# Adding the expert results with 28 tokens on a partition, by way of a copy of the residual in device memory

## The chip, the cores and the metric

The kernel runs on one core of one Trainium2 chip. The metric is the device time of one execution in microseconds. Here PE stands for TensorE, DVE for VectorE, ACT for ScalarE, POOL for GpSimd and SP for SyncE, as in the profile.

## The reference

A gated cross-attention block and a gated feed-forward block, over 32 sequences of 112 tokens of width 256, all float32. Cut to what matters:

```
x = x + tanh(g_xattn) * xattn(layernorm(x), ctx, ctx)     # 375 context rows, relu instead of softmax
x = x + tanh(g_ffn) * ffn(layernorm(x))
ffn(hs) = hs + 0.3 * moe(mla(hs))
mla: 16 heads, 8 wide; o = softmax(q k / sqrt 8) v; out projection
moe: router softmax, top 2 of 8 experts, each 256 -> 512 (gelu) -> 256, weighted sum
```

Each of the 3,584 tokens therefore ends as a residual part (everything but the experts), plus two expert rows of 256 numbers.

## The kernel before

Each engine has a program of its own; they meet at semaphores. There are three stages.

**Stage 1** (to about 535 us) is a software pipeline over the 32 sequences. A sequence lies with its 112 tokens on 112 partitions. At its end POOL writes the residual part of a sequence to `xb[112, 32, 256]` (L1283, semaphore `s_base`), where it stays in SBUF to the end of the kernel, and scatters each token's attention row twice to `rows_d` in device memory, sorted by expert (L1303). DVE then works out a table: which expert and which rows each of 63 tiles of 128 rows has.

**Stage 2** (about 560 to 763 us) walks over the 63 tiles. SP's queue does two things for a tile: `load_tile(t)` brings 128 rows of `rows_d` into a ring of eight `xt` buffers (L481), and `stage_expert(t)` copies the first matrix of the tile's expert, 256 KB, from one place of SBUF to a ring of four, `w1s` (L473). SP issues them in order: after the first eight tiles `load_tile(t)` waits until the results of tile t-8 have been scattered (L478, L479, `s_ysc`), and then comes `stage_expert(t-3)`. PE transposes `xt` (L806), multiplies by the staged matrix (L799), ACT applies gelu with four instructions (L944), PE multiplies by the second matrix (L812) one tile later, DVE adds the bias and weights the rows (L1221, L1226), and POOL scatters them with an indirect DMA to `y_d` (L1320). `y_d` has 2 x 3,584 rows of 1 KB; the two rows of a token are neighbours.

**Stage 3** is the tail: once all of `y_d` has landed, SP loads it in 16 pieces of two sequences, 448 KB each, 112 partitions, in runs of 2 KB, into four buffers in turn (L504). DVE adds the two expert rows of each token to `xb` (L1234, L1236), and ACT's queue stores the two sequences to the output in runs of 1 KB (L951). A load waits until the buffer's former contents have been added (L503).

Of the kernel before, what the change touches and what calls it, by code (L numbers as in the profile page):

```python
# [8 lines left out]
F32 = mybir.dt.float32  # L9
# [6 lines left out]
B, S, D = 32, 112, 256  # L16
# [9 lines left out]
T = B * S  # L26
# [5 lines left out]
XR = 8  # L32
WR = 4
EPS = 1e-5


C_ID = 0
# [28 lines left out]
def flamingo_block(nc, A, out):  # L66
# [15 lines left out]
    with ExitStack() as ctx:  # L82
        def sb(name, shape, dt=F32):
            return ctx.enter_context(nc.sbuf_tensor(name, shape, dt))
# [4 lines left out]
        def sem(name):  # L89
            return ctx.enter_context(nc.semaphore(name))  # L90

        rows_d = nc.dram_tensor("rows_d", (E * CAP, ROW), F32, kind="Internal").ap()
        y_d = nc.dram_tensor("y_d", (2 * T, D), F32, kind="Internal").ap()


# [27 lines left out]
        w1 = sb("w1", [128, E, DC, F])  # L123
        w2 = sb("w2", [128, E, FC, D])
# [15 lines left out]
        desc = con[0:S, C_DESC:C_DESC + E]  # L140


        xb = sb("xb", [S, B, D])
        ctx_in = sb("ctx_in", [128, 2, DC, S2])
        ctx_hi = sb("ctx_hi", [128, 2, DC, S2E], F32R)
        ctx_lo = sb("ctx_lo", [128, 2, DC, S2E], F32R)
# [70 lines left out]
        free1 = pT_all[:].rearrange("p a h s -> p (a h s)")  # L217
        free3 = kpT[:].rearrange("p a c s -> p (a c s)")
        free2 = vp_all[:].rearrange("p a c n -> p (a c n)")
# [20 lines left out]
        yb = free2[:, 0:2 * D].rearrange("p (a n) -> p a n", a=2)  # L240
        yt = free2[:, 2 * D:4 * D].rearrange("p (a n) -> p a n", a=2)

        yin = [free2[0:S, 0:4 * D], free3[0:S, 0:4 * D], free1[0:S, 0:4 * D], free1[0:S, 4 * D:8 * D]]


        sc4 = pb("sc4", [128, SH, 512])
# [51 lines left out]
        s_base = sem("s_base")  # L298
# [64 lines left out]
        s_tr = sem("s_tr")  # L363
        s_trv = sem("s_trv")
        s_y1 = sem("s_y1")
        s_yin = [sem("s_yin0"), sem("s_yin1"), sem("s_yin2"), sem("s_yin3")]
        s_ysum = sem("s_ysum")
        s_out_d = sem("s_out_d")
        s_started = sem("s_started")

        def pos(n):

            return max(n, 0) if isinstance(n, int) else n
# [30 lines left out]
        def tile_pipeline(eng, tiles):  # L404

            live = lambda t: 0 <= t < NT
            hi = XR + (NT - XR - 1) // XR * XR
            for t in range(-1, XR):
                tiles(t, t % XR, live)
            with eng.Fori(XR, hi - XR + 1, XR) as t:  # L410
                for k in range(XR):
                    tiles(t + k, k, lambda t: True)
            for t in range(hi, NT + 1):
                tiles(t, t % XR, live)
# [5 lines left out]
        def _(sp):  # L420
# [78 lines left out]

            for u in range(2):  # L500
                sp.wait_ge(s_ysc[u], 16 * ((NT + 1 - u) // 2))
            for g in range(B // 2):
                sp.wait_ge(s_ysum, pos(g - 3))  # L503
                nc.sync.dma_start(yin[g % 4].rearrange("p (b n) -> p b n", b=2),  # L504
                                  y_d[4 * S * g:4 * S * (g + 1), :].rearrange("(b p w) n -> p b (w n)", b=2, w=2))\
                    .then_inc(s_yin[g % 4], 16)
            sp.wait_ge(s_out_d, 16 * (B // 2))


        @block.tensor  # L510
# [309 lines left out]
        def _(act):  # L820
# [112 lines left out]
            act.wait_ge(s_table, 2)  # L933
            act.wait_ge(s_bias, 6)

            def tiles(t, par, live):
                v = par % 2
                if live(t):
                    e = act.value_load(table_e[0:1, t:t + 1] if isinstance(t, int) else table_e[0:1, bass.ds(t, 1)],
                                       min_val=0, max_val=E - 1)  # L940
                    act.wait_ge(s_h1, t + 1)
                    act.wait_ge(s_h2, pos(t - 1))
                    for f in range(FC):
                        last = a(hT[:, v, f, :], pa[:, v, f * TILE:(f + 1) * TILE], ACT.Gelu,  # L944
                                 bias=b1T[:, bass.ds(e, 1), f:f + 1].rearrange("p o f -> p (o f)"))
                    last.then_inc(s_hT_sb, 1)

            tile_pipeline(act, tiles)
            for g in range(B // 2):
                act.wait_ge(s_ysum, g + 1)  # L950
                nc.scalar.dma_start(out[2 * g:2 * g + 2].rearrange("b p n -> p b n"), xb[:, 2 * g:2 * g + 2, :])\  # L951
                    .then_inc(s_out_d, 16)


        @block.vector
        def _(dve):
# [5 lines left out]
            v.memset(zrow[:], 0.0).then_inc(s_setup, 1)  # L962
            v.memset(eps[:], EPS).then_inc(s_early, 1)
            v.memset(half[:], -0.5).then_inc(s_early, 1)
# [262 lines left out]

            tile_pipeline(dve, tiles)

            for g in range(B // 2):  # L1230
                yv = yin[g % 4].rearrange("p (b n) -> p b n", b=2)
                x = xb[:, 2 * g:2 * g + 2, :]
                dve.wait_ge(s_yin[g % 4], 16 * (g // 4 + 1))
                v.tensor_tensor(x, x, yv[:, :, 0:D], ALU.add).then_inc(s_y1, 1)  # L1234
                dve.wait_ge(s_y1, g + 1)
                v.tensor_tensor(x, x, yv[:, :, D:2 * D], ALU.add).then_inc(s_ysum, 1)  # L1236
# [128 lines left out]
```

## Time and profile before

| | |
|---|---|
| time, median of 3 runs | 801.23 us (801.2 to 801.88) |
| the profiled execution: time / span | 803.11 / 800.9 us |
| busy: PE, DVE, ACT, POOL | 85%, 59%, 55%, 38% |
| DMA, mean over the span | 89 GB/s |
| stage 1, start of stage 2, stage 2, tail (span) | 0 to 546, 546 to 561, 561 to 763, 763 to 801 us |

The profile is of a single execution; its span runs from the first to the last instruction, and some 2 us of its time lie around it. Idle time of an engine is put down to what released it. "SPq" and "ACTq" are the DMA issues of SyncE and ScalarE; the DMA share is the mean busy share of 16 DMA engines, and it can read a little over 1 because the packets of an engine overlap.

### The profile page before, as it was taken

The numbers are of one execution on the slowest core, as the hardware profiler recorded it, in microseconds if no ns is written. First come the engines' busy times: TensorE is split into PE (matmuls) and PEld (weight loads), VectorE is DVE, ScalarE is ACT, GpSimd is POOL, SyncE is SP. The second block draws the span as 40 slices with busy tenths as digits, with TensorE's granted clock in tenths as the row PEclk, the third lists the DMA queues.
The fourth block names the chain that finished last, engine by engine and source line by source line (L and its number), as shares of the span: only waits on it lengthen the run. The fifth ranks groups of instructions, "written<-read, shape, count | busy, mean of one in ns | idle before, by whom it ended". The sixth has DMA issues, their size and how long they took to land.

```text
span 800.9 us, 19853 instructions
## 1 busy us (share of the span) xinstructions
PE 684.8 (85%) x5701; PEld 588.6 (73%) x5702; DVE 474.7 (59%) x1551; ACT 441.6 (55%) x1160; POOL 306.0 (38%) x451
## 2 busy tenths in 40 slices
PE   2899999999999999999999999683899999999900
PEld 2888888888888888878878886441777787878800
DVE  4267787777777777777777776542233333333356
ACT  2477877777767777776777775431433333333300
POOL 2243454454454445545545443121122332332300
PEclk9999999999999999999999999767899999999965
DMA  5365311111110110111111100002344434344379
GB/s 168 130 211 182 123 51 32 37 55 31 37 56 31 37 55 31 36 44 42 34 34 55 31 18 8 6 13 58 129 141 138 151 138 140 134 148 142 122 233 317
DMA packets 50883, 71.65 MB, mean 89 GB/s; under 512 B 7588, under 2 KB 29986, under 8 KB 50722
## 3 DMA queue, kind: packets, MB, share of 16 engines
q1 hardware_dynamic: 34866, 46.27, 18.0%
q10 hardware_dynamic: 10912, 13.90, 5.1%
q0 software_dynamic: 5072, 11.08, 4.2%
q8 instruction: 16, 0.26, 0.1%
q14 instruction: 17, 0.14, 0.1%
HBM read 39.43 MB, written 16.19 MB: 69 GB/s over the span
## 4 chain that ended last, share of the span: by engine, by line
PE 68%; DMA 12%; issue 6%; ACT 5%; SPq 4%; DVE 3%; ACTq 0%; POOL 0%; POOLq 0%; DVEq 0%
PE pa L559 9%; PE sc L812 6%; PE pm L693 6%; PE pm L724 5%; DMA w<-w 5%; PE pm L519 4%; DMA y_d<-vp,kpT 4%; PE pm L701 4%; PE sc L650 4%; PE pa L745 3%; PE pa L799 3%; PE sc L536 3%; DMA pT<-y_d 3%; PE pa L623 3%; PE pa L625 3%
## 5 line engine op out<-in xcount | busy, mean ns | idle before, releaser
L944 ACT ACTIVATE pT<-pa,b1T 128x128 f32<-128x128 f32 x252 | 71.7, 368 | 122.6 <-PE pa L799 122.6
L812 PE MATMUL sc<-w,pT 128*128 x504 | 122.4, 386 | 1.2 <-issue 0.5
L1320 POOL DMA_INDIRECT y_d<-vp,kpT x63 | 61.6, 978 | 158.8 <-DVE vp L1226 154.7
L812 PEld LDWEIGHTS sc<-w,pT 128*128 128x128 f32 x504 | 90.7, 190 | 16.2 <-issue 4.1
L1221 DVE TENSOR_TENSOR vp<-sc,b 128x256 f32<-128x256 f32 x63 | 26.8, 425 | 102.8 <-PE sc L812 102.8
L799 PEld LDWEIGHTS pa<-pT,w 128*128 128x128 f32 x504 | 64.8, 195 | 30.9 <-issue 18.4
L1303 POOL DMA_INDIRECT rows_d<-row,slots x64 | 63.4, 991 | 58.9 <-issue 37.3
L799 PE MATMUL pa<-pT,w 128*128 128x128 f32 x504 | 70.9, 285 | 17.3 <-DMA w<-w 16.9
L1013 DVE TENSOR_REDUCE mx<-sc 112x8 f32<-112x896 f32 x64 | 69.4, 1084 | 5.4 <-PE sc L536 5.3
L1020 DVE TENSOR_TENSOR pT<-sc,mx 112x896 f32<-112x896 f32 x64 | 69.9, 1092 | 3.3
L650 PE MATMUL sc<-con,pT 112*112 112x112 f32 x512 | 61.9, 265 | 2.5 <-ACT pT L852 2.5
L1276 POOL TENSOR_TENSOR ctx_lo<-ctx_in,ctx_hi 128x750 fp32r<-128x750 f32 x32 | 53.0, 1658 | 14.9 <-DVE wv_lo L976 9.6
L650 PEld LDWEIGHTS sc<-con,pT 112*112 112x112 f32 x512 | 54.0, 137 | 3.2 <-ACT pT L852 3.1
L1307 POOL TENSOR_TENSOR vare<-mv,eps 112x1 f32<-112x1 f32 x32 | 6.1, 189 | 130.2 <-DVE mv L1146 130.2
L623 PE MATMUL pa<-wv_hi,ctx_hi 128*125 128x256 f32 x192 | 54.0, 281 | 0.0
L625 PE MATMUL pa<-wv_hi,ctx_lo 128*125 128x256 f32 x192 | 54.0, 281 | 0.0
L624 PE MATMUL pa<-wv_lo,ctx_hi 128*125 128x256 f32 x192 | 53.7, 280 | 0.0
L693 PE MATMUL pm<-qpT,kpT 128*125 128x112 f32 x384 | 49.3, 278 | 0.8 <-ACT qpT L864 0.8
L724 PE MATMUL pm<-vp,lgT 125*112 125x256 f32 x192 | 46.8, 380 | 0.4 <-DVE lgT L1079 0.4
L693 PEld LDWEIGHTS pm<-qpT,kpT 128*125 128x125 f32 x384 | 44.5, 189 | 0.9 <-ACT qpT L864 0.9
L1217 DVE COPY pT<-pm 128x128 f32<-128x128 f32 x63 | 18.4, 292 | 39.1 <-PE pm L806 38.3
L904 ACT ACTIVATE kx_hi<-k_hi,con 128x112 fp32r<-128x112 f32 x128 | 39.2, 394 | 0.0
(188 smaller groups left out, 1659.6 us busy)
## 6 DMA issues: line engine op xcount, KB each, us to landing
w<-w SPq DMA_DIRECT2D x63, 256.0 KB, 2.4
ctx_in<-in_ctx SPq DMA_DIRECT2D x32, 375.0 KB, 3.2
w<-in_w ACTq DMA_DIRECT2D x4, 2048.0 KB, 10.6
kpT<-rows_d SPq DMA_DIRECT2D x63, 65.0 KB, 1.9
xs<-in_x SPq DMA_DIRECT2D x32, 112.0 KB, 2.0
pT<-y_d SPq DMA_DIRECT2D x8, 448.0 KB, 6.1
out<-xb ACTq DMA_DIRECT2D x16, 224.0 KB, 6.0
vp<-y_d SPq DMA_DIRECT2D x4, 448.0 KB, 5.6
```

Source lines behind the costliest of these rows:

```text
L559: last = mm(pa[:, m, 0:S2E], w[:, d, m * 128:(m + 1) * 128], x[:, u(0), d, :], start=start and d == 0, stop=stop and d == DC - 1)
L623: mm(o, ctx_hi[:, u(0), d, c * KP:(c + 1) * KP], wv_hi[:, d, :], start=False, stop=False)
L625: return mm(o, ctx_lo[:, u(0), d, c * KP:(c + 1) * KP], wv_hi[:, d, :], start=False, stop=d == DC - 1)
L650: last = nc.tensor.transpose(sc4[0:S, 2 * half_ + h // SH, (h % SH) * S:(h % SH + 1) * S], probs[:, 8 * half_ + h, :], ident[0:S, 0:S])
L693: last = mm(pm[1][0:KP, c * S:(c + 1) * S], kpT[:, u(0), d, c * KP:(c + 1) * KP], qpT[:, u(0), d, :], start=d == 0, stop=d == DC - 1)
L724: last = mm(pm[1][0:S, 0:D], lgT[:, u(0), c, :], vp[:, u(0), c, :], start=c == 0, stop=c == KC - 1)
L799: last = mm(pa[:, v, f * TILE:(f + 1) * TILE], w1s[:, k, f * 128:(f + 1) * 128], xtT[:, v, :], start=True, stop=True)
L812: last = mm(pt[:, v1, 0:D], hT[:, v1, f, :], w2[:, bass.ds(e, 1), f, :].rearrange("p o f -> p (o f)"), start=f == 0, stop=f == FC - 1)
L944: last = a(hT[:, v, f, :], pa[:, v, f * TILE:(f + 1) * TILE], ACT.Gelu, bias=b1T[:, bass.ds(e, 1), f:f + 1].rearrange("p o f -> p (o f)"))
L1013: v.tensor_reduce(mx[:, u(2), 8 * half_:8 * half_ + 8], sc4[0:S, g, 0:SH * S].rearrange("p g (j t) -> p g j t", j=SH), AX.X, ALU.max).then ...
L1020: return v.tensor_tensor(probs[:, 8 * half_:8 * half_ + 8, :].rearrange("p (g j) t -> p g j t", g=2), sc4[0:S, g, 0:SH * S].rearrange("p g ...
L1303: g.indirect_dma_start(rows_d[:, :], bass.IndirectOffsetOnAxis(ap=slots[:, w, k:k + 1], axis=0), row[:, w, k, :], None).then_inc(s_scat[w] ...
```

## The change

At the end of stage 1, before its first gelu, ACT's queue stores `xb` (3.67 MB) to a new tensor `base_d` in device memory with four DMAs in runs of 1 KB. Ahead of the gelu of tile 7 it waits until that has landed and issues four DMAs that load it back into the same SBUF bytes, now on 128 partitions with 28 neighbouring tokens on each, in runs of 7 KB. The tail is cut by tokens of a partition: seven loads of four tokens on each of 128 partitions, in runs of 8 KB, 1 MB each, into places of `w1` and `w2` that have no further use, so that none of them waits; seven pairs of additions; and seven stores in runs of 4 KB, 512 KB each.

```
+        base_d = nc.dram_tensor("base_d", (T, D), F32, kind="Internal").ap()
...
-        xb = sb("xb", [S, B, D])
+        xb_all = sb("xb", [128, B * D])
+        xb = xb_all[0:S, :].rearrange("p (b n) -> p b n", b=B)
+        xt_rows = xb_all[:, 0:TOK * D].rearrange("p (k n) -> p k n", k=TOK)
...
+        yin = [(w1_flat if g < 4 else w2_flat)[:, 2048 * (g % 4):2048 * (g % 4 + 1)] for g in range(TOK // GRP)]
...
-            for g in range(B // 2):
-                sp.wait_ge(s_ysum, pos(g - 3))
-                nc.sync.dma_start(yin[g % 4].rearrange("p (b n) -> p b n", b=2),
-                                  y_d[4 * S * g:4 * S * (g + 1), :].rearrange("(b p w) n -> p b (w n)", b=2, w=2))\
-                    .then_inc(s_yin[g % 4], 16)
+            for g in range(TOK // GRP):
+                nc.sync.dma_start(yin[g].rearrange("p (k n) -> p k n", k=GRP),
+                                  y_d.rearrange("(p k w) n -> p k (w n)", k=TOK, w=2)[:, GRP * g:GRP * (g + 1), :])\
+                    .then_inc(s_yin[g], 16)
...
+            act.wait_ge(s_base, B)
+            for k in range(4):
+                nc.scalar.dma_start(base_d[8 * S * k:8 * S * (k + 1), :].rearrange("(b p) n -> p b n", p=S),
+                                    xb[:, 8 * k:8 * k + 8, :]).then_inc(s_bst, 16)
...
+                if isinstance(t, int) and t == XR - 1:
+                    act.wait_ge(s_bst, 16 * 4)
+                    for k in range(4):
+                        nc.scalar.dma_start(xt_rows[:, 7 * k:7 * k + 7, :],
+                                            base_d.rearrange("(p k) n -> p k n", k=TOK)[:, 7 * k:7 * k + 7, :]).then_inc(s_bld, 16)
...
+            for g in range(TOK // GRP):
                 act.wait_ge(s_ysum, g + 1)
+                nc.scalar.dma_start(rows[:, GRP * g:GRP * (g + 1), :], xt_rows[:, GRP * g:GRP * (g + 1), :]).then_inc(s_out_d, 16)
...
+            dve.wait_ge(s_bld, 16 * 4)
+            for g in range(TOK // GRP):
+                yv = yin[g].rearrange("p (k n) -> p k n", k=GRP)
+                x = xt_rows[:, GRP * g:GRP * (g + 1), :]
+                dve.wait_ge(s_yin[g], 16)
```

Here `TOK` is 28, `GRP` is 4, `S` is 112 and `XR` is 8. The two additions of a group are those of before, on 128 partitions and 1,024 numbers instead of 112 and 512.

## Rows read from the trace of the kernel before

**Rows 1.** Stretches: us, busy PE, PEld, DVE, ACT, POOL, granted clock, DMA share, GB/s
```profile
620.00:760.00 140.00, 132.00 (x760) 111.94 (x759) 47.35 (x134) 51.30 (x180) 43.99 (x45) 1.00 0.40 140
760.00:801.00 41.00, 1.38 (x7) 0.87 (x5) 23.70 (x36) 0.00 (x0) 1.95 (x2) 0.58 0.82 269
```

**Rows 2.** The tail in order of time: start, us, instruction, idle before
```profile
765.54 0.35 SPq L504 DMA_DIRECT2D vp<-y_d  x1
...
796.68 0.69 DVE L1234 TENSOR_TENSOR xb<-xb,pT 112x512 f32<-112x512 f32 x1 [0.37 <-DMA pT<-y_d]
```

**Rows 3.** Instructions on the tile xb: duration ns min/median/max, first and last start
```profile
L951 ACTq DMA_DIRECT2D out<-xb x16: 323/365/369, 770.9 to 798.1; - x16
```

**Rows 4.** Stretches of the tail, columns as in rows 1
```profile
768.00:772.00 4.00, 0.00 (x0) 0.00 (x0) 2.26 (x4) 0.00 (x0) 0.00 (x0) 0.50 1.06 286
...
784.00:788.00 4.00, 0.00 (x0) 0.00 (x0) 2.94 (x5) 0.00 (x0) 0.00 (x0) 0.50 1.06 359
```

**Rows 5.** DMA queues between 765 and 801 us: packets, MB, share of 16 engines
```profile
q1 hardware_dynamic: 3840, 7.34, 62.3%
q10 hardware_dynamic: 3840, 3.67, 31.0%
```

**Rows 6.** Stretches early in stage 1, while 2 MB of expert weights arrive; columns as rows 1
```profile
31.50:33.00 1.50, 1.50 (x16) 1.50 (x14) 0.52 (x2) 0.62 (x2) 1.42 (x3) 1.00 1.03 376
33.00:34.50 1.50, 1.50 (x15) 1.50 (x15) 0.09 (x1) 0.36 (x1) 1.25 (x4) 1.00 1.05 400
```

**Rows 7.** The chain that ended last, in stage 2: start, us, what
```profile
626.31 1.13 PE pa L799 x8
...
631.31 2.48 DMA y_d<-vp,kpT
...
635.99 2.33 DMA w<-w
638.54 1.24 PE pa L799 x8
```

**Rows 8.** Groups of instructions between 570 and 762 us: busy, mean ns, idle before
```profile
L799 PE MATMUL pa<-pT,w 128*128 128x128 f32 x480 | 66.1, 281 | 11.0 <-DMA w<-w 10.5
```

**Rows 9.** The chain again, at its longest copy of an expert matrix
```profile
605.76 4.12 DMA w<-w
```

**Rows 10.** PE in order of time, the instruction behind that copy
```profile
610.11 1.13 PE L799 MATMUL pa<-pT,w 128*128 128x128 f32 x8 [1.11 <-DMA w<-w]
```

**Rows 11.** The start of stage 2 in order of time
```profile
547.18 3.52 ACTq L931 DMA_DIRECT2D rows_d<-zrow  x4
552.95 5.21 SPq L481 DMA_DIRECT2D kpT<-rows_d  x5
...
558.88 0.64 SPq L473 DMA_DIRECT2D w<-w  x1
...
561.38 2.07 PE L799 MATMUL pa<-pT,w 128*128 128x128 f32 x8 [5.89 <-DMA w<-w]
```

**Rows 12.** Gelu of tiles 6 and 7, and the matmul that reads tile 7's
```profile
581.67 1.14 ACT L944 ACTIVATE pT<-pa,b1T 128x128 f32<-128x128 f32 x4 [2.31 <-PE pa L799]
...
584.49 1.14 ACT L944 ACTIVATE pT<-pa,b1T 128x128 f32<-128x128 f32 x4 [1.68 <-PE pa L799]
...
587.80 1.99 PE L812 MATMUL sc<-w,pT 128*128 x8 [0.19 <-issue]
```

**Rows 13.** DMA issues: all of ctx_in, then those at 28.54 and at 41.35 us: count, KB, us to landing
```profile
ctx_in<-in_ctx SPq DMA_DIRECT2D x32, 375.0 KB, 3.2
...
ctx_in<-in_ctx SPq DMA_DIRECT2D x1, 375.0 KB, 8.2
...
ctx_in<-in_ctx SPq DMA_DIRECT2D x1, 375.0 KB, 6.9
```

**Rows 14.** ACT's queue loads of expert weights: duration ns, first and last start
```profile
L833 ACTq DMA_DIRECT2D w<-in_w x4: 387/400/478, 27.8 to 69.4; - x4
```

**Rows 15.** DVE additions by shape: busy, mean ns, idle before
```profile
L1234 DVE TENSOR_TENSOR xb<-xb,pT 112x512 f32<-112x512 f32 x8 | 5.5, 692 | 3.7 <-DMA pT<-y_d 3.7
L1020 DVE TENSOR_TENSOR pT<-sc,mx 112x896 f32<-112x896 f32 x64 | 69.9, 1092 | 3.3
```

More of the change, by code:

```diff
@@ L34 @@
 EPS = 1e-5
+TOK = T // 128
+GRP = 4
 C_ID = 0
@@ L241, in flamingo_block @@
         yt = free2[:, 2 * D:4 * D].rearrange("p (a n) -> p a n", a=2)
-        yin = [free2[0:S, 0:4 * D], free3[0:S, 0:4 * D], free1[0:S, 0:4 * D], free1[0:S, 4 * D:8 * D]]
+        w1_flat = w1[:].rearrange("p e c f -> p (e c f)")
+        w2_flat = w2[:].rearrange("p e c f -> p (e c f)")
+        yin = [(w1_flat if g < 4 else w2_flat)[:, 2048 * (g % 4):2048 * (g % 4 + 1)] for g in range(TOK // GRP)]
         sc4 = pb("sc4", [128, SH, 512])
@@ L365, in flamingo_block @@
         s_y1 = sem("s_y1")
-        s_yin = [sem("s_yin0"), sem("s_yin1"), sem("s_yin2"), sem("s_yin3")]
+        s_yin = [sem(f"s_yin{g}") for g in range(TOK // GRP)]
+        s_bst = sem("s_bst")
+        s_bld = sem("s_bld")
         s_ysum = sem("s_ysum")
@@ L501, in _ @@
                 sp.wait_ge(s_ysc[u], 16 * ((NT + 1 - u) // 2))
-            for g in range(B // 2):
-                sp.wait_ge(s_ysum, pos(g - 3))
-                nc.sync.dma_start(yin[g % 4].rearrange("p (b n) -> p b n", b=2),
-                                  y_d[4 * S * g:4 * S * (g + 1), :].rearrange("(b p w) n -> p b (w n)", b=2, w=2))\
-                    .then_inc(s_yin[g % 4], 16)
-            sp.wait_ge(s_out_d, 16 * (B // 2))
+            for g in range(TOK // GRP):
+                nc.sync.dma_start(yin[g].rearrange("p (k n) -> p k n", k=GRP),
+                                  y_d.rearrange("(p k w) n -> p k (w n)", k=TOK, w=2)[:, GRP * g:GRP * (g + 1), :])\
+                    .then_inc(s_yin[g], 16)
+            sp.wait_ge(s_out_d, 16 * (TOK // GRP))
         @block.tensor
@@ L948, in _ @@
             tile_pipeline(act, tiles)
-            for g in range(B // 2):
+            rows = out.rearrange("b p n -> (b p) n").rearrange("(p k) n -> p k n", k=TOK)
+            for g in range(TOK // GRP):
                 act.wait_ge(s_ysum, g + 1)
-                nc.scalar.dma_start(out[2 * g:2 * g + 2].rearrange("b p n -> p b n"), xb[:, 2 * g:2 * g + 2, :])\
-                    .then_inc(s_out_d, 16)
+                nc.scalar.dma_start(rows[:, GRP * g:GRP * (g + 1), :], xt_rows[:, GRP * g:GRP * (g + 1), :]).then_inc(s_out_d, 16)
         @block.vector
@@ L1228, in _ @@
             tile_pipeline(dve, tiles)
[L1230 to L1233, printed above, removed]
+            dve.wait_ge(s_bld, 16 * 4)
[3 more added lines that the diff above has]
+                dve.wait_ge(s_yin[g], 16)
                 v.tensor_tensor(x, x, yv[:, :, 0:D], ALU.add).then_inc(s_y1, 1)
```

## The prediction

> **What bounds the kernel now.** I read the busy shares by stretch first, then the tail in order of time, then the chain of waits back through stage 2, and last the DMA rows. In stage 2 PE is busy 132.0 of 140 us and the DMA engines 40% [rows 1]; in the tail PE has nothing to do and the DMA engines are the busiest thing [rows 1]. The tail runs from the first load's issue at 765.54 [rows 2] to 800.9, 35.4 us. Its adds don't bound it: an add takes 0.69 us, 32 of them 22 us. In the middle of the tail the DMA share stands at 1.06 in both rows, with 286 GB/s in the first and 359 in the later one [rows 4]. So the waits for a free buffer, which the change removes, cost nothing by themselves: the DMA engines never run dry. Only fewer bytes or a higher rate shortens the tail, and the bytes stay (7.34 MB in, 3.67 MB out [rows 5]).
>
> In stage 2 the chain must be read closely. It goes from the first matmul of a tile (626.31), by way of its second matmul, DVE and POOL, through the scatter to `y_d` (2.48 us), SP's two issues and the copy of an expert matrix (2.33 us), to the first matmul four tiles on (638.54) [rows 7]: 12.2 us for four tiles. That ring turns on the latency of two DMAs. PE waits 10.5 us in all for such copies [rows 8]. A copy that took 4.12 us instead of about 2.35 [rows 9] held PE up 1.11 us [rows 10]. Stage 2 has nearly no room for slower DMAs, though it uses 40% of them.
>
> **What the change costs: the store.** ACT's earlier issues end at 547.18 + 3.52 = 550.7 [rows 11], and what it waits for has long come, so four stores go out by about 552.5. In the tail 3.67 MB in 1 KB runs took 31.0% of 16 engines' 36 us [rows 5], so 11.2 us of all sixteen: they are busy to about 563.5. In it fall the first five tile loads and the first expert copy, issued at 558.88, for which PE waits 5.89 us until 561.38 [rows 11]. From there on PE sets the start of stage 2, so each us of lateness is lost. If the engines take turns piece by piece, the copy's 8 pieces on an engine (128 partitions over 16) each wait for 1 KB, at 25 bytes per ns and engine (400 GB/s over 16, [rows 6]) 0.04 us: +0.3. If the copy, with the tile loads ahead of it in SP's queue, lands only after the store, about 564.4: +3.0. I take +1.5, nearer the middle since only the last third of the store lies behind the copy's issue. ACT's own four issues are hidden: its first gelu comes after PE's matmul at 561.38.
>
> **The load back.** It goes out after the gelu of tile 6, which ends at 582.8 [rows 12]. Four issues at about 0.40 us [rows 14] with their gaps take 1.8 us, to 584.6; gelu 7 was to start at 584.49, and the matmul that needs it at 587.80 [rows 12]. So 0.1 us of delay is covered by over 2 us; if that cover went, it would be a few tenths. The store's semaphore is long up. The bytes are the price: 3.67 MB at 400 GB/s less stage 2's own 140 is 14 us, at the full rate 9.2. In about a dozen us one turn of the ring is caught, with one scatter and one copy, each 8 pieces an engine. Each piece that waits for one run of 7 KB loses 0.29 us, so 2.3 us a DMA and 4.6 for both. No row shows these DMAs beside such runs. The nearest: a context load (also 8 pieces an engine) takes 3.2 us usually, but 8.2 and 6.9 when issued just behind a 2 MB weight load [rows 13]: +3.7 to +5.0 a DMA, by which both together cost 7.4 to 10. From below, the copy that came 1.8 us late held PE 1.1 us [rows 9, 10], so with both delayed that little it would be about 1.5. I take +4.6, since the four loads are not all queued ahead of each victim. The Trainium skill ("DMA: Bandwidth & Descriptors", Queues, rings and completion order) says that an engine drains a packet of typically 9 to 17 descriptors from one ring before it turns to the next. By it a victim would wait for 63 to 119 KB, an estimated 2.5 to 4.8 us a DMA, and the two 5 to 10; the context loads of rows 13 agree better with this than with single pieces.
>
> **The tail.** Adds: the cost per number is (1,092 - 692) / 384 = 1.04 ns [rows 15], so an add of 1,024 numbers takes 692 + 533 = 1.23 us, and a group 2.5 with gaps; seven groups, 17.5 us, stay under the DMA. The rate: runs of 1 KB and 2 KB cost the same (3.67 MB in 31.0%, 7.34 MB in 62.3% [rows 5]), so longer runs alone should give little. But loads alone on 112 partitions ran at 286 GB/s [rows 4], weight loads on 128 partitions in the same 2 KB runs at 376 to 400 [rows 6]. I take 390 for the new tail. A DMA's fixed part: the last store is issued at 798.1 [rows 3] and the span ends at 800.9; its 224 KB take 0.6 of the 2.8 us, so 2.2 is fixed. Until the last load lands, 7.34 MB of loads and some 2.4 MB of stores have moved (2.1 if stores get a third of the engines, 2.6 if all five issued by then are through): 9.75 MB at 390 is 25.0 us, + 2.2, from 765.54: 792.7. Two adds: 795.2. The last store, 512 KB: 2.2 + 1.3, to 798.7. That is 2.2 us earlier. Note what it gives back: behind the last load came 0.7 + 0.7 + 2.8 us before, and 6.0 now. Bounds: at 359 GB/s the same sum ends at 800.9, gain 0; at 400 with the last stores in one unbroken flow, 11.01 / 0.4 + 2.2 = 29.7 us, 795.2, gain 5.7.
>
> **Sum:** 1.5 + 4.6 - 2.2 = +3.9 us. The profiled execution of before took 803.11 (span 800.9), so its like would take 807.0; the runs shown lie 1.9 lower, and 801.23 + 3.9 = 805.1.
>
> **The rivals.**
> *A, the forecast*, 0.42.
> *B, transfers stand behind the whole traffic.* For it speak the context loads [rows 13]. The first copy comes 3.0 us late; the copy of tile 8 waits for nearly all of the 9.2 us load, and some 7.5 us stay lost, as the ring of four tiles starts again from the late tile. The stores of the tail queue up behind the loads, too, which lets them flow unbroken: gain 4. Sum +6.5, 807.7. PE may also run slowly after so long a stop, as its first eight matmuls at 561.38 took 2.07 us against 1.13 later [rows 11, 7]: one more us. Against it: only part of the store lies ahead of the first copy. 0.20.
> *C, the traffic slips through, and the kernel is faster.* If a scatter and a copy lose only 0.5 us together, because the idle 60% of the DMA engines take the load in gaps, stage 2 pays 0.5 + 0.3, and the tail at 400 GB/s gives 2.9: -2.1, 799.1. It decides once the two stage-2 prices together fall below the tail's gain of 2.2. For it: 60% idle. Against it: rows 9, 10 and 13. 0.20.
> *D, the tail gains nothing*, as the device memory and not the partitions set its rate: 359 GB/s after as before [rows 4]. Then +6.1, 807.3. Against it stand 376 and 400 [rows 6]. 0.18. The skill's same page (Where 436 GB/s comes from) puts transfers to and from HBM at about 358 GB/s a core, by which D would hold; the trace exceeds it in rows 6.
>
> **How the numbers follow.** A measurement of this kernel can tell about 0.2%, 1.6 us, from no change. A's own range is 801.5 to 808.5: of its 0.42 some 0.13 lies within 1.6 us and 0.03 below. C's 0.20 is 0.17 faster and 0.03 the same. B and D are slower. Faster 0.20, same 0.16, slower 0.64. The range must take in C's time at its lower end and most of B at its upper, and leaves out C's extreme (no cost and gain 5.7) and B's (3 + 10): 798.6 to 810.
>
> **What would show it.** Of the profile after: the first L799 of stage 2 later than 561.4, by 1.5 us, with the copy ahead of it over 2.4 us; expert copies and `y_d` scatters issued between 583 and 598 landing in 4 to 6 us, with PE waiting there; the first load of the tail issued some 6 us later than 765.54; then loads alone at over 370 GB/s and a tail of 33.2 us instead of 35.4. I am wrong if the stage-2 DMAs keep their 2.4 us beside the load back (C), if PE stands still for 7 us and more (B), or if the tail's rate stays below 360 (D) or passes 400, in which case the longer runs do count.

## The result, and the profile after

The changed kernel takes 810.04 us (median of 4 runs, 809.16 to 811.51) against 801.23: a ratio of 1.011, 95% interval 1.0092 to 1.0128. It is 8.8 us slower, where +3.9 was forecast and 810.0 was the upper end of the range. Its profiled execution has a span of 809.7 us, also 8.8 more than the 800.9 of before, so the profile can be used for the sums. Of e5's seven executions below one fell into a slower state (904.1 us) and has no part in its ratio; all other runs are in the fast state.

The first view of the profile after is the one by stretches (us; busy PE, PEld, DVE, ACT, POOL; granted clock; DMA share; GB/s): the start of stage 2, the load back, and the tail.

```profile
553.00:561.00 8.00, 0.00 (x0) 0.00 (x0) 0.00 (x0) 0.00 (x0) 0.00 (x0) 0.50 1.02 307
...
574.00:576.00 2.00, 2.00 (x7) 1.64 (x6) 0.00 (x0) 0.00 (x0) 0.00 (x0) 0.50 0.38 135
576.00:578.00 2.00, 2.00 (x14) 1.90 (x13) 1.07 (x3) 0.86 (x4) 0.28 (x1) 0.93 0.04 8
...
598.00:600.00 2.00, 0.33 (x1) 0.33 (x2) 0.00 (x0) 0.00 (x0) 0.98 (x1) 0.50 1.05 434
...
782.00:786.00 4.00, 0.00 (x0) 0.00 (x0) 1.22 (x1) 0.00 (x0) 0.00 (x0) 0.50 1.00 420
...
798.00:802.00 4.00, 0.00 (x0) 0.00 (x0) 2.73 (x3) 0.00 (x0) 0.00 (x0) 0.50 1.03 430
```

Two new stretches of full DMA engines stand ahead of the tail, and beside each PE stands still for several us (beside the first it did so before, too, but only until 561.38). The tail itself, in stretches of 4 us, moves 376 to 431 GB/s between 782 and 802 us, where the tail of before moved 286 to 385 between 768 and 796.

Next PE and SP's queue in order of time, at the start of stage 2, at the load back and at the tail (start, us, instruction, idle before):

```profile
554.55 8.62 SPq L490 DMA_DIRECT2D kpT<-rows_d  x5
564.80 0.64 SPq L482 DMA_DIRECT2D w<-w  x1
...
567.30 2.08 PE L807 MATMUL pa<-pT,w 128*128 128x128 f32 x8 [5.80 <-DMA w<-w]
...
572.08 3.77 PE L820 MATMUL sc<-w,pT 128*128 x8
575.64 1.36 PE L807 MATMUL pa<-pT,w 128*128 128x128 f32 x8
...
591.84 1.89 PE L820 MATMUL sc<-w,pT 128*128 x8
599.67 2.07 PE L807 MATMUL pa<-pT,w 128*128 128x128 f32 x8 [5.95 <-DMA w<-w]
...
779.78 3.48 SPq L512 DMA_DIRECT2D w<-y_d  x7
```

The lines that were L473, L481, L799 and L812 are L482, L490, L807 and L820 now. PE starts stage 2 at 567.30 instead of 561.38 [rows 11], 5.9 us later (0.6 of it is there at the end of stage 1: ACT's padding stores begin at 547.81 instead of 547.18, but that point lies anywhere from 545.49 to 548.89 in the profiles below). The five tile loads take SP 8.62 us instead of 5.21. The last scatter is issued 14.2 us later, at 777.68 instead of 763.45. So 8.3 us are lost between the first matmul of stage 2 and its last scatter. This is the least sharp of the terms: the stretch took 202.1 us before and 210.4 after, but in the seven profiles below that have no copies beside stage 2 (e1, e5 to e8, e11, e12) it took 200.4 to 205.0. The tail lasts from 779.78 to 809.7, 29.9 us instead of 35.4: 5.4 us gained. The sum is 0.6 + 5.3 + 8.3 - 5.4 = 8.8.

Why SP is slow shows in the chain that ended last, of the profile after. L488 is SP's read of a row number from the table in SBUF, L478 its read of an expert's number:

```profile
553.05 1.03 SPq L488
...
554.95 1.17 SPq L488
...
557.42 1.02 SPq L488
...
559.26 1.26 SPq L488
...
561.35 1.05 SPq L488
...
563.22 1.19 SPq L478
...
565.49 0.28 SPq L488
...
590.96 8.50 DMA w<-w
```

The first and the last of these six reads in the chain of before, where the lines are L479 and L469:

```profile
552.21 0.28 SPq L479
...
558.21 0.27 SPq L469
```

A read takes 0.28 us, as at 565.49; before, the same six took 0.26 to 0.28 each. While the store's data flows each takes 1.0 to 1.3, six together 6.7 instead of 1.6: 5.1 of the 5.3 us. The last line of the chain after is the load back's price: an expert copy that takes 8.50 us instead of 2.4, behind which PE stands idle from 593.7 to 599.67. After this stop PE is slow as well: the granted clock is 0.50 at 598 to 600 us, the eight matmuls at 599.67 take 2.07 us instead of 1.16, and the second-layer ones behind them 2.6 instead of 2.0, some 1.5 us together.

Last, the DMA queues of the tail after, 776 to 811 us (packets, MB, share of 16 engines), against rows 5:

```profile
q1 hardware_dynamic: 1008, 7.34, 52.6%
q10 hardware_dynamic: 1008, 3.67, 25.6%
```

Over 35 us that is 295 and 143 engine-us, against 359 and 179 of 36 us before: the same bytes cost a fifth less.

### The profile page after: what moved, and what is told of

The parts are those of the page before. It is cut to its first block, busy times and chain, and to the rows that moved or that the text cites. A ratio compares the mean times of both kernels' runs of the same rounds, so it can differ in the third digit from the quotient of the medians.

```text
span 809.7 us, 19826 instructions
## 1 busy us (share of the span) xinstructions
PE 687.7 (85%) x5701; PEld 591.1 (73%) x5702; DVE 469.6 (58%) x1533; ACT 441.8 (55%) x1160; POOL 306.3 (38%) x451
## 4 chain that ended last, share of the span: by engine, by line
PE 68%; DMA 12%; issue 6%; SPq 5%; ACT 4%; DVE 3%; ACTq 0%; POOL 0%; POOLq 0%; DVEq 0%
PE pa L567 9%; PE sc L820 6%; PE pm L701 6%; PE pm L732 5%; DMA w<-w 5%; PE pm L527 4%; DMA y_d<-vp,kpT 4%; PE pa L807 4%; PE pm L709 4%; PE pa L753 3%; PE sc L544 3%; PE sc L658 3%; PE pa L631 3%; PE pa L633 3%; PE pa L632 3%
## 5 line engine op out<-in xcount | busy, mean ns | idle before, releaser
L820 PE MATMUL sc<-w,pT 128*128 x504 | 124.8, 392 | 0.6 <-issue 0.4
L820 PEld LDWEIGHTS sc<-w,pT 128*128 128x128 f32 x504 | 92.5, 194 | 15.9 <-issue 3.8
L807 PEld LDWEIGHTS pa<-pT,w 128*128 128x128 f32 x504 | 66.4, 199 | 36.2 <-issue 24.5
L807 PE MATMUL pa<-pT,w 128*128 128x128 f32 x504 | 72.6, 289 | 22.7 <-DMA w<-w 22.4
```

The costliest lines, as they stand in the source:

```text
L807: last = mm(pa[:, v, f * TILE:(f + 1) * TILE], w1s[:, k, f * 128:(f + 1) * 128], xtT[:, v, :], start=True, stop=True)
L820: last = mm(pt[:, v1, 0:D], hT[:, v1, f, :], w2[:, bass.ds(e, 1), f, :].rearrange("p o f -> p (o f)"), start=f == 0, stop=f == FC - 1)
```

## The experiments

All were compared with the kernel before on the same chip. In these jobs that kernel's own runs spread from 800.6 to 807.8 us, so a ratio carries 0.2 to 0.35%, and a difference of two ratios 2 to 3 us; where stretches of the profile can tell more, they are used. A difference of two ratios is turned into us with 803.

**e1: the tail alone.** Left out are the store and the load back, so residual rows and expert rows of different tokens are added.

```
+                    nc.scalar.dma_start(xb_all[S:128, 0:TOK * D], A["x"][0:4]...).then_inc(s_bld, 16)
...
-            for k in range(4):
-                nc.scalar.dma_start(base_d[8 * S * k:8 * S * (k + 1), :]...
...
-                if isinstance(t, int) and t == XR - 1:
-                    act.wait_ge(s_bst, 16 * 4)
-                    for k in range(4):
-                        nc.scalar.dma_start(xt_rows[:, 7 * k:7 * k + 7, :], ...
```

> The new tail alone: no store of xb, no load back; the residual stays in the layout of before, so the kernel adds residual rows and expert rows of different tokens. Partitions 112 to 127 of xb are filled once early in stage 1 by a 448 KB load. My theory, that the tail gains by itself what its stretch shows in the changed kernel (35.4 to 29.9 us) and that the copies cost the rest: 801.2 - 5.4 = 795.8. Rival, that the tail only looks shorter because the late stage 2 hands it a quieter device memory or that part of the delay belongs to something else in the new kernel: over 798.

Measured: 797.25 us (796.5 to 798.16), ratio 0.9915 (0.9888 to 0.9941), 6.8 us faster by the ratio. The tail lasts 30.2 us (765.5 to 795.7), 5.2 less than before. By the ratio the gain is 4.7 to 9.0 us, which takes in the theory's 5.4 and leaves out the rival's, under 3.2. So the gain is there without the copies.

**e2: tail and store.**

```
-                if isinstance(t, int) and t == XR - 1:
-                    act.wait_ge(s_bst, 16 * 4)
...
+            dve.wait_ge(s_bst, 16 * 4)
```

> As the tail alone, with the store of xb to base_d ahead of stage 2, and without the load back (rows of different tokens are added, as before). Theory: the store costs what the start of stage 2 shows, 5.3 to 5.9 us, nothing is won back later: 801.1 to 801.7, that is 5.3 to 5.9 over the tail alone, and SP's reads of the table next to the first tile loads take 1.0 us and more instead of 0.28. My prediction's term was 1.5, that is 797.3. Rival, that a late start makes the ring of four tiles catch up: under 4 us over the tail alone.

Measured: 802.88, ratio 0.9994 (0.9978 to 1.0011): 6.3 us over e1. SP's six table reads took 0.92 to 1.20 us again. PE started at 567.25, against 559.65 in e1; 2.1 of these 7.6 us were there at the padding stores, so 5.5 come behind them. There is a second part, which I had not seen. In order of time, e2 and then e1:

```profile
567.25 2.08 PE L807 MATMUL pa<-pT,w 128*128 128x128 f32 x8 [5.73 <-DMA w<-w]
569.97 2.05 PE L807 MATMUL pa<-pT,w 128*128 128x128 f32 x8 [0.43 <-issue]
575.59 1.19 PE L807 MATMUL pa<-pT,w 128*128 128x128 f32 x8
```

```profile
559.65 2.07 PE L807 MATMUL pa<-pT,w 128*128 128x128 f32 x8 [5.97 <-DMA w<-w]
562.37 1.59 PE L807 MATMUL pa<-pT,w 128*128 128x128 f32 x8 [0.43 <-DMA w<-w]
566.24 1.05 PE L807 MATMUL pa<-pT,w 128*128 128x128 f32 x8
```

From the first to the third tile go 8.3 us instead of 6.6. In the kernel after, the granted clock is still 0.50 (1.2 GHz) at 574 to 576 us and 0.93 in the next stretch, and before those first tiles PE had been idle since 546.8 but for one transpose; the first second-layer matmuls take 3.77 us instead of 2.0. That is 1.75 us more, and the kernel after pays it too (8.3 us from the first to the third tile; before, 6.6). It goes with the longer stop of PE ahead of the first tile in all four kernels with a store there; e11, which has none, shows 7.7, so it isn't fixed. 5.5 + 1.75 = 7.2 agrees with the 6.3 of this run within its error.

**e3: tail and load back.** The load back reads `x` itself, so the output holds the input as residual.

```
-            for k in range(4):
-                nc.scalar.dma_start(base_d[8 * S * k:8 * S * (k + 1), :]...
...
-                                            base_d.rearrange("(p k) n -> p k n", k=TOK)[:, 7 * k:7 * k + 7, :])
+                                            A["x"].rearrange("b p n -> (b p) n").rearrange("(p k) n -> p k n", k=TOK)[:, 7 * k:7 * k + 7, :])
```

> The new tail and the load back ahead of tile 7, without the store; the load back reads the input x in place of base_d, in the same runs, so the residual in the output is the input. Theory: it costs the 8.3 us by which the last scatter is later in the changed kernel after the start of stage 2 is taken off: 804 (795.8 + 8.3), with one expert copy of over 8 us. If the prediction's turn-taking piece by piece held, 4.6: 800.4. If some of the 8.3 is an after-effect of the store (other phase of the ring), it is less than 7.

Measured: 804.43, ratio 1.0016 (0.9999 to 1.0033): 8.1 us over e1. One line of its chain says why:

```profile
582.88 8.46 DMA w<-w
```

The parts add up within their errors: -6.8 + 6.3 + 8.1 = +7.6, against 8.8 (7.4 to 10.3) for the whole change.

**e4: the load back in runs of 1 KB**, in the kernel after.

```
-                        nc.scalar.dma_start(xt_rows[:, 7 * k:7 * k + 7, :], ...[:, 7 * k:7 * k + 7, :])
+                        nc.scalar.dma_start(xt_rows[:, k:TOK:4, :], ...[:, k:TOK:4, :])
```

> The changed kernel whole, but each of the four loads back takes every fourth token, so it moves in runs of 1 KB instead of 7 KB, same bytes, same number of DMAs. Rival theory, that the 7 KB runs are what holds stage 2's small pieces up (turn-taking by run): the expert copy behind it takes some 3 us and the kernel 803 to 805. Theory, that the transfers stand behind all queued bytes whatever the runs: the copy still takes 8 to 11 us and the time stays at 809 to 812, rather longer, as 1 KB runs move at a lower rate.

Measured: 812.3 (811.89 to 813.29), ratio 1.0108 (1.0074 to 1.0143), as the kernel after. In its chain now a scatter and a copy are late, not one copy alone:

```profile
593.09 6.72 DMA y_d<-vp,kpT
601.83 6.51 DMA w<-w
```

So the length of the runs does not set the delay, and pieces do not take turns one by one: eight turns behind runs of 1 KB would have cost 0.3 us, and each of the two DMAs is 4 us late. The same chain has two of SP's reads beside this load back:

```profile
599.97 0.27 SPq L488
...
601.16 0.26 SPq L478
```

Between 594 and 602 us the DMA share is 0.95 to 1.08, and all four reads there take 0.26 to 0.28 us. (Beside the load back of the kernel after, one read took 0.90 and one 0.49; beside that of e3, 0.27 to 0.54.) So busy DMA engines alone don't make the reads slow as the store does.

**e5: the same copies at another place.** Nothing is left out; this computes all of it.

```
+                if static and i == B - 2:
+                    act.wait_ge(s_base, 24)
+                    for k in range(3):
+                        nc.scalar.dma_start(base_d[8 * S * k:8 * S * (k + 1), :]..., xb[:, 8 * k:8 * k + 8, :]).then_inc(s_bst, 16)
+                if static and i == B + 1:
+                    act.wait_ge(s_base, B)
+                    nc.scalar.dma_start(base_d[24 * S:32 * S, :]..., xb[:, 24:32, :]).then_inc(s_bst, 16)
+                if static and i == B + 2:
+                    act.wait_ge(s_bst, 16 * 4)
+                    for k in range(4):
+                        nc.scalar.dma_start(xt_rows[:, TOK // 4 * k:TOK // 4 * (k + 1), :], ...).then_inc(s_bld, 16)
```

> The changed kernel whole, with the same four stores and four loads back at another place: three stores at the head of ACT's iteration 30 of stage 1, the fourth in iteration 33, and the loads back in iteration 34, while the pipeline of stage 1 runs empty and the DMA engines move under 15 GB/s. Theory, that the copies cost only because they stand beside SP's table reads and stage 2's ring: within 1 us of the tail alone, 5 to 6 us faster than the kernel before. Rival, that 7.3 MB of copies cost about the same wherever they stand, or that they now hold up the scatters to rows_d or the padding: at or above the time of before.

Measured: 797.21, ratio 0.992 (0.9892 to 0.9947), 6.4 us faster than before. The loads back go out at 528.3 us. SP's table reads are 0.27 to 0.28 us again (five of them from 553.68 to 558.87), and the span equals that of e1, 795.7. The 7.3 MB of copies cost nothing that can be measured here (e5 and e12 are at 0.992 and 0.993, e1 at 0.9915, with errors of 0.2 to 0.3%); it is their place that cost. This version beats both kernels.

**e6, e7, e8: what makes the tail's rate.** All on e5. e6 takes the tokens of a group seven apart, so loads run in 2 KB and stores in 1 KB:

```
-                                  ...[:, GRP * g:GRP * (g + 1), :])
+                                  ...[:, g:TOK:TOK // GRP, :])
```

> As the kernel before it, but each tail load takes tokens g, g + 7, g + 14, g + 21 of a partition, in runs of 2 KB, and each store likewise in runs of 1 KB: the run lengths of before on 128 partitions, with the same seven loads and stores. If the partitions make the rate (as my prediction argued), the tail keeps its 420 GB/s and the time is within 1 us of the kernel with long runs. If the runs make it, the tail falls to 350 GB/s or less and it is 4 to 6 us slower than with long runs.

e7 keeps the long runs but has 112 partitions of 32 tokens:

```
-TOK = T // 128
+TOK = T // 112
-        xt_rows = xb_all[:, 0:TOK * D].rearrange("p (k n) -> p k n", k=TOK)
+        xt_rows = xb_all[0:S, 0:TOK * D].rearrange("p (k n) -> p k n", k=TOK)
```

> As the kernel with the moved copies, but 32 tokens on each of 112 partitions: eight loads of 8 KB runs, 896 KB each, and eight stores of 4 KB runs. If the partitions make the rate, loads alone run at 290 GB/s and the tail is about that of before, 4 to 5 us slower than on 128 partitions. If the runs make it, over 400 GB/s and within 1.5 us of the kernel on 128.

e8 has both edits.

> 112 partitions and the short runs of before (2 KB in, 1 KB out), but eight loads issued at once with no wait for a buffer. If neither the waits nor the size of a load mattered, its tail is as long as that of before, 35 us; a gain would belong to the loads issued ahead.

| | runs, partitions | ratio (interval) | tail, first load to end | early in the tail, GB/s |
|---|---|---|---|---|
| before | short, 112 | | 35.4 us | 286 |
| e5 | long, 128 | 0.992 (0.9892 to 0.9947) | 30.1 | 428 |
| e6 | short, 128 | 0.996 (0.9936 to 0.9985) | 31.7 | 370 to 390 |
| e7 | long, 112 | 0.9994 (0.9973 to 1.0015) | 35.8 | 279 to 297 |
| e8 | short, 112 | 1.0024 (1.0003 to 1.0045) | 35.7 | 281 to 284 |

The rates of the last column come from stretches of 4 us between 766 and 778 us (before: 768 to 772), with the loads alone or beside the first store. For e7, such a stretch and a later one with more stores in it (columns as in the first fence):

```profile
770.00:774.00 4.00, 0.00 (x0) 0.00 (x0) 3.21 (x3) 0.00 (x0) 0.00 (x0) 0.50 1.02 279
...
786.00:790.00 4.00, 0.00 (x0) 0.00 (x0) 2.45 (x2) 0.00 (x0) 0.00 (x0) 0.50 1.02 396
```

On 112 partitions the new tail is worth nothing, however long the runs, and e8's 35.7 us show that the loads issued ahead without a wait bring nothing either. On 128 the short runs lose 1.6 us of 5.3 (3.2 by the ratios, with an error of 3), which is neither the 1 us of the one theory nor the 4 to 6 of the other. The partitions make the rate, and the runs add a little. The difference lies mostly early in the tail: from 782 to 790 us, with stores beside the loads, e7 and e8 move 396 to 402 GB/s, against 416 to 427 in e5. The Trainium skill ("SBUF — State Buffer", Door 1: The DMA port swizzle) counts how many of 16 ports a range of partitions reaches; its first 64 partitions share eight ports, eight partitions each, so a load on 112 should take as long as one on 128, an estimated 7/8 of the rate, 375 GB/s. The direction agrees, but e7's 279 to 297 are less than that.

**e9: half of the store**, on e2; sequences 16 to 31 are not stored.

```
-            for k in range(4):
+            for k in range(2):
```

> The tail and the store alone (no load back), but only two of the four stores, 1.8 MB, so the residual of sequences 16 to 31 is stored nowhere. Theory, that SP's table reads take 1.0 to 1.2 us instead of 0.28 for as long as store data flows: they are slow until about 558 us only, two or three instead of six are slow, and the delay of stage 2 is 2 to 3 us instead of 5.6. Rival, that the delay comes from ACT's queue or from something fixed: over 4.5 us.

Measured: 801.26, ratio 0.9963 (0.9939 to 0.9986), 3.9 us over e1, which with an error of 3 doesn't decide; the profile does. SP's reads in its chain:

```profile
553.11 0.95 SPq L488
...
554.93 0.83 SPq L488
...
557.07 1.28 SPq L488
...
559.17 0.27 SPq L488
```

Three are slow and the next are not: they are slow while the store's data flows, at 275 to 318 GB/s until 559 us; from 559 to 560 it is 117. ACT's two issues are over at 552.7, so they are not the cause. PE starts at 564.54, 2.3 us later than before when 0.9 of an earlier lag is taken off, as the theory had it (with four stores it was 5.3 to 5.5), and its third tile comes 8.3 us after the first, so the slow clock is paid in full.

**e10: the load back in seven pieces**, on e3: 512 KB ahead of each of tiles 1 to 7.

```
-                if isinstance(t, int) and t == XR - 1:
-                    for k in range(4):
+                if isinstance(t, int) and 1 <= t <= 7:
+                    nc.scalar.dma_start(xt_rows[:, 4 * t - 4:4 * t, :], ...[:, 4 * t - 4:4 * t, :])
```

> The tail and the load back alone (no store; it reads the input), cut into seven DMAs of 512 KB, one ahead of each of tiles 1 to 7, instead of four of 896 KB ahead of tile 7. Theory, that a transfer stands behind the bytes queued ahead of it: each piece holds the stage's DMAs up for at most 1.3 us, the first tiles have slack of 2 us (no scatter is waited for before tile 8), and the cost is 1 to 4 us over the tail alone instead of 7. Rival, that the cost goes by bytes moved beside stage 2, wherever: 6 to 8.

Measured: 805.47, ratio 1.002 (0.9995 to 1.0045), 8.4 us over e1. My expectation of 1 to 4 us fell, the rival's 6 to 8 held. The DMAs of its chain:

```profile
570.85 5.34 DMA y_d<-vp,kpT
578.23 4.85 DMA w<-w
589.65 4.39 DMA y_d<-vp,kpT
```

Three DMAs of the ring, one after the other, come 1.9 to 2.9 us late, each beside a piece of 512 KB, an estimated 1.3 us of work at 400 GB/s. Spreading the bytes inside stage 2 only spreads the price.

**e11 and e12: groups of two tokens**, 14 loads and 14 stores, beside e5 once more.

```
-GRP = 4
+GRP = 2
```

> The kernel with the moved copies and a tail of 14 groups of two tokens: loads of 512 KB in 4 KB runs, adds of 512 numbers, stores of 256 KB in 2 KB runs. Theory: the rate stays over 400 GB/s, and behind the last load come 1.4 + 2.2 + 0.6 us instead of 2.5 + 3.5, so 1.5 to 2 us faster than with groups of four. Rival, that shorter runs and twice the DMAs take that back: within 0.7 us of it or slower.

> The kernel with the moved copies again, unchanged, for a comparison on one chip with the 14 groups: 5 to 6.5 us faster than the kernel before.

Measured: 797.93, ratio 0.9926 (0.9906 to 0.9946), and 797.15, ratio 0.9928 (0.9908 to 0.9948): no difference, though the ratios alone could not tell 2 us. Behind the last load's landing at 797.04 there are only 4.0 us in e11, but its tail is 30.5 us long, e12's 29.6. The shorter end is given back, perhaps where its rate falls to 349 GB/s between 778 and 782 us (e5's falls to 377 once).

## Why the prediction was wrong

- **What bounds the kernel: right.** The tail is bound by the DMA engines, stage 2 by a ring of two DMA latencies. e3, e4 and e10 show the ring: late scatters and copies stand in the chain, and most of their lateness is lost.
- **The store, +1.5: 5.3 + 1.75 = 7.0 in the profile, 6.3 by e2.** This is the first step that failed. I let only the expert copy wait for the store's packets. The copy, 2.5 us here and 3.1 in e2, was hardly late. What was late was its issue: I took SP's reads of the table as fixed, and beside the store they take four times as long, 5.1 us in all. The prediction named the DMAs that fall beside the store, but not the register reads between them. Why a store slows them, and e4's load back doesn't, stays open. Another 1.75 us came from PE's clock, a cost that I had put only into rival B. (By its own times, 4.6 of the store's 11.2 us lay behind the copy's issue, more than the third that it names.)
- **The load back, +4.6: 8.3 - 1.75 = 6.6 in the profile, 8.1 by e3** (0.0101 of the ratio), each with an error of 2 to 3. This is the second step that failed: turn-taking piece by piece, as e4 shows. Not two DMAs were late by 2.3 us each, but one copy by 6.1, and some 1.5 us of slow clock came behind PE's stop. The context loads [rows 13] were the better price: +3.7 to +5.0 a DMA, 7.4 to 10 for two. I had them as the upper bound and chose a mechanism over them. The place was right (tiles 7 and 8), and so was ACT's issue: hidden.
- **The Trainium skill's rule** ("DMA: Bandwidth & Descriptors", Queues, rings and completion order), a packet of 9 to 17 descriptors at a time, gave 5 to 10 us, and 6.6 and 8.1 lie in it. But for runs of 1 KB the same rule gives an estimated 0.4 to 0.7 us a DMA, where e4 shows 4. So it fits the one case and not the other; what the engines' turns really are stays open.
- **The tail, -2.2: -5.4.** That the partitions make the rate was right (e6, e7). From 782.0, 2.2 us after the first load's issue, until the last load landed at 804.1 the DMA engines moved 413 GB/s, where I had taken 390: 1.4 of the 3.2 us. As much came from the bytes, 9.1 MB until then and not 9.75, as fewer stores had gone ahead of the last load, and 0.4 from the end behind it, 5.6 us instead of 6.0. The weight loads [rows 6] had runs of 2 KB; e6, with the same runs, moves 370 to 401. That 1 KB and 2 KB cost the same [rows 5] was read on 112 partitions, where 8 KB are no better either (e7), and I carried it over to 128. The adds took 1.22 us as worked out.
- **The rivals.** C fell with e2 and e3. D fell with the tail's 376 to 431 GB/s. The limit of about 358 GB/s for transfers to and from HBM, which the Trainium skill names ("DMA: Bandwidth & Descriptors", Where 436 GB/s comes from), does not hold in this tail. B came nearest: one copy waiting for most of the load back is what the chain shows, its 7.5 us lie between 6.6 and 8.1, PE's slow clock came with it, its gain of 4 is near, and its store of 3.0 was still too small by half.
- **The sum.** By the profile the errors were +5.5 (store), +2.0 (load back), -3.2 (tail), and 0.6 that stood at the end of stage 1; by the ratios of e1 to e3, +4.8, +3.5 and -4.6. Either way the tail's larger gain hid part of what the copies cost beyond the forecast: by luck the time came out only just past the end of the range. The upper end of the range was built from the bounds of two terms; the table reads were in neither, and the store alone came to more than twice its bound of 3.0.

## What to carry to other kernels

Idle bandwidth is not idle latency: a stage that uses 40% of the DMA engines, but whose chain goes through two DMAs every four tiles, paid 6 to 8 us for an estimated 9 us of foreign traffic, in one piece or in seven. Put bulk copies where no chain goes through a DMA or, beside stores, a register read, here the drain of stage 1, where 7.3 MB cost nothing measurable. And read what a queue does between its DMAs, since that can be what slows.

## What the runs showed of the hardware that was not expected

- SP's read of a register from SBUF took 0.28 us, but 0.83 to 1.28 us beside stores at some 300 GB/s, and was back at 0.27 with their end (e9). Beside loads back that filled the DMA engines as much, with runs of 1 KB, four reads took 0.26 to 0.28 (e4).
- Early in the tail, with few stores or none beside them, loads on 112 partitions ran at 279 to 297 GB/s, with runs of 8 KB (e7) as of 2 KB (e8); on 128 partitions at 428 and 370 to 390 GB/s (e5, e6). With more stores beside them the gap shrank to 396 to 402 against 416 to 427. Why 112 lose so much wasn't tried further.
- A piece of traffic of 512 KB, an estimated 1.3 us of work, made the DMA beside it 1.9 to 2.9 us late (e10).
